# Handing time slots from TensorE to ScalarE and VectorE one at a time in a graph-convolution kernel

**Profiler page.** One profiled execution on the slowest core, in us unless ns is written; L12 is line 12 of the kernel. 1 busy time (PEld: TensorE's weight loads), 2 busy tenths in 40 slices (PEclk: granted clock), 3 DMA queues, 4 the chain that ended last, 5 costly groups with the idle time before them and its releaser, 6 DMA issues.

```text
span 2189.6 us, 24014 instructions
## 1 busy us (share of the span) xinstructions
PE 2048.5 (94%) x8612; PEld 1623.9 (74%) x8612; DVE 1648.9 (75%) x2309; ACT 685.0 (31%) x863; POOL 1377.9 (63%) x1060
## 2 busy tenths in 40 slices
PE   0849999999999999999999999999999999999998
PEld 0427778787887778877787777877788778888886
DVE  6697998499975999679984999759996678733333
ACT  0314332333333332233323332233322333222221
POOL 0105677576765766666775767757666667676665
PEclk9979999999999999999999999999999999999999
DMA  9645868576875868658685767758675455555554
GB/s 369 251 162 203 307 243 314 220 270 245 294 273 202 301 238 307 248 220 312 241 310 214 271 240 298 281 203 305 234 289 207 183 202 212 216 207 214 219 213 152
DMA packets 133685, 541.34 MB, mean 247 GB/s; under 512 B 15040, under 2 KB 15552, under 8 KB 119232
## 3 DMA queue, kind: packets, MB, share of 16 engines
q1 hardware_dynamic: 133568, 539.82, 66.1%
HBM read 405.54 MB, written 134.22 MB: 247 GB/s over the span
## 4 chain that ended last, share of the span: by engine, by line
PE 75%; DVE 19%; issue 3%; DMA 2%; ACT 1%; SPq 0%; POOL 0%; POOLq 0%; DVEq 0%
PE ps_y L309 18%; PE ps_y L310 18%; PE ps_y L311 18%; PE ps_out L335 5%; PE ps_out L338 5%; PE ps_out L337 5%; PE ps_out L336 5%; DVE rest L587 3%; DVE low L578 3%; DVE o_sb L636 3%; DVE xs L531 2%; DVE work L557 2%; DVE work L558 2%; DMA stage<-x_time_dram 1%; DVE y_lo L630 1%
## 5 line engine op out<-in xcount | busy, mean ns | idle before, releaser
L492 POOL TENSOR_TENSOR o_sb<-o_sb,x_nat 128x512 f32<-128x512 f32 x512 | 675.0, 1340 | 621.5 <-DVE o_sb L636 621.5
L309 PE MATMUL ps_y<-adj_hi,xt_hi 128*128 128x512 f32 x2048 | 818.5, 400 | 28.8 <-DVE adj_lo L595 28.7
L310 PE MATMUL ps_y<-adj_lo,xt_hi 128*128 128x512 f32 x2048 | 801.4, 391 | 0.0
L311 PE MATMUL ps_y<-adj_hi,xt_lo 128*128 128x512 f32 x2048 | 800.6, 391 | 0.0
L486 POOL TENSOR_TENSOR xt_lo<-xt_in,xt_hi 128x512 fp32r<-128x512 f32 x512 | 672.3, 1334 | 130.3 <-ACT xt_hi L446 129.3
L630 DVE TENSOR_TENSOR y_lo<-ps_y,y_hi 128x1024 fp32r<-128x1024 f32 x256 | 312.6, 1221 | 427.2 <-ACT y_hi L452 427.2
L452 ACT CAST y_hi<-ps_y 128x1024 fp32r<-128x1024 f32 x256 | 259.4, 1013 | 981.5 <-PE ps_y L311 981.3
L309 PEld LDWEIGHTS ps_y<-adj_hi,xt_hi 128*128 128x128 f32 x2048 | 388.1, 189 | 120.2 <-DVE adj_lo L595 29.2
L310 PEld LDWEIGHTS ps_y<-adj_lo,xt_hi 128*128 128x128 f32 x2048 | 387.5, 189 | 90.2 <-issue 9.0
L311 PEld LDWEIGHTS ps_y<-adj_hi,xt_lo 128*128 128x128 f32 x2048 | 386.3, 189 | 82.8
L636 DVE SCALAR_TENSOR_TENSOR o_sb<-ps_out,cb_sb,emb_sb 128x1024 f32<-128x1024 f32 x256 | 326.4, 1275 | 12.8 <-PE ps_out L338 12.8
(11 more groups left out here) (73 smaller groups left out, 965.3 us busy)
## 6 DMA issues: line engine op xcount, KB each, us to landing
xt_in<-xt_dram SPq DMA_DIRECT2D x256, 512.0 KB, 3.5
x_nat<-x_dram SPq DMA_DIRECT2D x256, 512.0 KB, 4.5
out_dram<-o_sb SPq DMA_DIRECT2D x256, 512.0 KB, 2.8
stage<-x_time_dram SPq DMA_DIRECT2D x112, 1024.0 KB, 7.8
stage<-x_dram SPq DMA_DIRECT2D x16, 1024.0 KB, 4.8
cw_sb<-cw_dram SPq DMA_DIRECT2D x1, 1024.0 KB, 7.9
cwa_sb<-cwa_dram SPq DMA_DIRECT2D x1, 1024.0 KB, 10.6
memT_sb<-mem_t_dram SPq DMA_DIRECT2D x1, 256.0 KB, 7.7
```

Of the source, the lines that this page charges most:

```text
L309: nc.tensor.matmul(o, xt_hi[:, g % XS, s, i, :], hi, start=i == 0, stop=False)
L310: nc.tensor.matmul(o, xt_hi[:, g % XS, s, i, :], lo, start=False, stop=False)
L311: last = nc.tensor.matmul(o, xt_lo[:, g % XS, s, i, :], hi, start=False, stop=i == NT - 1)
L492: nc.gpsimd.tensor_tensor(o_sb[:, g % OB, s, :], o_sb[:, g % OB, s, :], x_nat[:, g % XN, s, :], ALU.add).then_inc(row_done, 1)
```

**Timings so far.**

- Time, median of 3: 2192.21 us (2191.41 to 2193.02)
- Profiled execution: 2191.44 us, span 2189.6 us
- PE matmul busy: 2048.5 us (94%)
- DVE busy: 1648.9 us (75%)
- POOL busy: 1377.9 us (63%)
- ACT busy: 685.0 us (31%)
- Chain that ended last: PE 75%, DVE 19%, issue 3%, DMA 2%, ACT 1%
- Granted PE clock, mean: 0.984

**Computes.**

```python
B, C, N, T = (8, 128, 512, 64)
xw = jnp.einsum('bcnt,dc->bdnt', x, W_w) + W_b[None, :, None, None]
x_in = jnp.transpose(xw, (0, 3, 2, 1))
h = x_in.sum(axis=1)
e = h @ a_vec[:c] + jnp.transpose(h @ a_vec[c:], (0, 2, 1))
adj1 = jax.nn.softmax(jax.nn.relu(jnp.einsum('btnc,mc->bnm', x_in, memory) * scale), axis=-1)
adj2 = jax.nn.softmax(jax.nn.relu(jnp.einsum('bnc,bmc->bnm', h, h) * scale), axis=-1)
adj_f = jnp.stack([adj1, adj2], axis=-1) @ fc_w[0] + fc_b[0]
adj_w = jax.nn.softmax(e * cw + adj_f * cwa, axis=-1)
k = int(n * 0.8)                       # the 409 largest of each row of 512 stay
_, idx = jax.lax.top_k(adj_w, k)
mask = jnp.zeros_like(adj_w).at[bi, ni, idx].set(1.0)
adj = adj_w * mask
xh = jnp.einsum('bcnt,bnm->bcmt', xw, adj)
xh = jnp.einsum('bcnt,cd->bdnt', xh, theta)
out = jnp.einsum('bcnt,dc->bdnt', xh, conv_w) + conv_b[None, :, None, None]
return out * emb + skip                # skip = x
```

**Modification.** The semaphores `node_done`, `yl_ready`, `yh_ready`, `mix_done` and `scaled_ready` count slots and no longer pairs. The cast and the subtraction of y, and the scaling, become two instructions of 128 x 512 each in place of one of 128 x 1024, each with its own wait. The matmuls, the buffers and the program order of the engines' pieces stay.

```diff
@@ -299,8 +299,8 @@
             def node(g, s):
                 b = g // PAIRS
                 pe.wait_ge(xl_ready, 2 * g + s + 1)
-                if s == 0 and g >= YB:
-                    pe.wait_ge(yl_ready, g - YB + 1)
+                if g >= YB:
+                    pe.wait_ge(yl_ready, 2 * (g - YB) + s + 1)
                 o = ps_y[g % YB][:, s, :]
                 for i in range(NT):
                     if g % PAIRS == 0 and s == 0:
@@ -309,8 +309,7 @@
                     nc.tensor.matmul(o, xt_hi[:, g % XS, s, i, :], hi, start=i == 0, stop=False)
                     nc.tensor.matmul(o, xt_hi[:, g % XS, s, i, :], lo, start=False, stop=False)
                     last = nc.tensor.matmul(o, xt_lo[:, g % XS, s, i, :], hi, start=False, stop=i == NT - 1)
-                if s == 1:
-                    last.then_inc(node_done, 1)
+                last.then_inc(node_done, 1)
 
             def sum_columns(b):
                 if b + 1 < B:
@@ -325,18 +324,18 @@
 
             def channel_mix(g):
                 b = g // PAIRS
-                pe.wait_ge(yl_ready, g + 1)
-                if g >= 1:
-                    pe.wait_ge(scaled_ready, g)
                 if g % PAIRS == 0:
                     pe.wait_ge(colsum_split, b + 1)
                 for s in range(2):
+                    pe.wait_ge(yl_ready, 2 * g + s + 1)
+                    if g >= 1:
+                        pe.wait_ge(scaled_ready, 2 * (g - 1) + s + 1)
                     o = ps_out[:, s, :]
                     nc.tensor.matmul(o, p_split[:, 0, :], y_hi[:, g % YB, s, :], start=True, stop=False)
                     nc.tensor.matmul(o, p_split[:, 1, :], y_hi[:, g % YB, s, :], start=False, stop=False)
                     nc.tensor.matmul(o, p_split[:, 0, :], y_lo[:, g % YB, s, :], start=False, stop=False)
                     last = nc.tensor.matmul(o, pb_parts[:, :], colsum[:, b % 2, :], start=False, stop=True)
-                last.then_inc(mix_done, 1)
+                    last.then_inc(mix_done, 1)
 
             project_h(0)
             project_wh(0)
@@ -410,7 +409,7 @@
 
             def high_adj(a, i):
                 if a >= 2:
-                    act.wait_ge(node_done, PAIRS * (a - 1))
+                    act.wait_ge(node_done, 2 * PAIRS * (a - 1))
                 act.wait_ge(masked, a * NT + i + 1)
                 nc.scalar.copy(adj_hi[:, a % 2, i, :], prob[:, i, :]).then_inc(ahi_ready, 1)
 
@@ -442,14 +441,15 @@
                 if g < STEPS:
                     act.wait_ge(xt_landed[g % XT], 16 * (g // XT + 1))
                     if g >= XS:
-                        act.wait_ge(node_done, g - XS + 1)
+                        act.wait_ge(node_done, 2 * (g - XS + 1))
                     nc.scalar.copy(xt_hi[:, g % XS, :, :, :], xt_in[:, g % XT, :, :, :]).then_inc(xh_ready, 1)
 
             def split_y(g):
-                act.wait_ge(node_done, g + 1)
-                if g >= YB:
-                    act.wait_ge(mix_done, g - YB + 1)
-                nc.scalar.copy(y_hi[:, g % YB, :, :], ps_y[g % YB][:, :, :]).then_inc(yh_ready, 1)
+                for s in range(2):
+                    act.wait_ge(node_done, 2 * g + s + 1)
+                    if g >= YB:
+                        act.wait_ge(mix_done, 2 * (g - YB) + s + 1)
+                    nc.scalar.copy(y_hi[:, g % YB, s, :], ps_y[g % YB][:, s, :]).then_inc(yh_ready, 1)
 
             for g in range(2):
                 split_x(g)
@@ -487,8 +487,8 @@
 
             def add_skip(g):
                 pool.wait_ge(xn_landed[g % XN], 16 * (g // XN + 1))
-                pool.wait_ge(scaled_ready, g + 1)
                 for s in range(2):
+                    pool.wait_ge(scaled_ready, 2 * g + s + 1)
                     nc.gpsimd.tensor_tensor(o_sb[:, g % OB, s, :], o_sb[:, g % OB, s, :], x_nat[:, g % XN, s, :], ALU.add).then_inc(row_done, 1)
 
             for g in range(2):
@@ -626,14 +626,16 @@
                         take_wh1(r)
 
             def split_y(g):
-                dve.wait_ge(yh_ready, g + 1)
-                V.tensor_tensor(y_lo[:, g % YB, :, :], ps_y[g % YB][:, :, :], y_hi[:, g % YB, :, :], ALU.subtract).then_inc(yl_ready, 1)
+                for s in range(2):
+                    dve.wait_ge(yh_ready, 2 * g + s + 1)
+                    V.tensor_tensor(y_lo[:, g % YB, s, :], ps_y[g % YB][:, s, :], y_hi[:, g % YB, s, :], ALU.subtract).then_inc(yl_ready, 1)
 
             def scale_out(g):
-                dve.wait_ge(mix_done, g + 1)
                 if g >= OB:
                     dve.wait_ge(stored[g % OB], 16 * (g // OB))
-                V.scalar_tensor_tensor(o_sb[:, g % OB, :, :], ps_out[:, :, :], cb_sb[:, 0:1], emb_sb[:, None, :].to_broadcast([P, 2, N]), ALU.add, ALU.mult).then_inc(scaled_ready, 1)
+                for s in range(2):
+                    dve.wait_ge(mix_done, 2 * g + s + 1)
+                    V.scalar_tensor_tensor(o_sb[:, g % OB, s, :], ps_out[:, s, :], cb_sb[:, 0:1], emb_sb[:, :], ALU.add, ALU.mult).then_inc(scaled_ready, 1)
 
             for j in range(CHUNKS):
                 add_time(0, j)
```

**Predicted.** TensorE was taken to set the pace, losing 7.32 us per 250 us window to VectorE. Winning about 3.3 us a batch gives 20 us over some 6 batches, plus one to two at the end: 2171 us, range 2157 to 2187.

**Effect.** Change in run time: -0.89%.

The changed kernel takes 2172.23 us (2171.81 to 2175.9), the kernel before 2192.61 us beside it: a ratio of 0.9911, 95% interval 0.9899 to 0.9923, some 20 us faster. The profiled execution has a span of 2170.3 us where it was 2189.6.

A forecast was written before the change was run, and what follows sets the result against it.

The forecast's parts named there:

- the gain could lie only where VectorE is late: Main stretch: TensorE loses 7.32 us of a 250 us window waiting for VectorE; earlier hand-overs elsewhere free nothing.
- the column-sum hand-over and the two stretches were to win 20 us by shorter waits: Per batch, together about 3.3 us of the 7.3 us TensorE loses; over some 6 batches 20 us.
- The column-sum hand-over wins 1.0 us a batch.: In front of the scores, where TensorE waits 2.2 us per window for VectorE's column-sum split: 1.0 us won per batch.
- Matmuls at the lower clock count for nothing.: Matmuls after a wait, taking 0.43 us where 0.24 is usual, may become fewer; nothing was counted for them.
- Each of two stretches wins 1.6 us at its ends and pays 0.3 to 0.6 inside.: Per batch, each stretch where VectorE runs the chain: 1.6 us won at its ends, 0.3 to 0.6 paid inside.
- the 0.12 of the forecast: Price on VectorE: each split of a subtraction or scaling adds about 0.06 us, 0.12 us a step.
- About 1.0 us from the first slot's cast and subtraction, and 0.6 us from the mix starting after half of the scaling: Where VectorE is late: first-slot work overlaps TensorE's second slot, saving 1.0 us; the mix starts 0.6 us sooner.
- The end of the program wins one to two us.: At the program's end, one to two us more, beyond the 20 us from some 6 batches.
- The strongest way to the other side: splitting costs VectorE time and no wait shrinks, some 2201 us.: VectorE saturated for whole stretches: extra operations cost 0.2 us a step over eight steps per batch, about 2201 us.

**Why the prediction was right, and which of its terms were not.**

The main cause: TensorE, which sets the pace, waited at four places for VectorE, and the change lets VectorE hand over there sooner; everywhere else the steps are the same, 1672.7 and 1672.8 us. Of the 19.3 us of span, 8.3 lie at the hand-over of the column sums (which VectorE splits into a high and a low part once a batch) to the next batch's scores, 5.6 in the 14th to 16th step of a batch and 1.5 in its fourth, two stretches in which VectorE is behind, and 3.4 at the end of the program. The remaining 0.5 us lie ahead of the first mix, where both kernels do the same. The forecast was 2171 us in a range of 2157 to 2187, the time is 2172.23 us. That the gain could lie only where VectorE is late was right. That the sum came within some 1 us of the time was luck: the column-sum hand-over and the two stretches were to win 20 us by shorter waits, and won 10.3; 5.1 us of clock, counted at nothing, and a larger gain at the end made up most of the rest.

- *The column-sum hand-over wins 1.0 us a batch.* The wait in front of the scores fell from 2.19 to 1.65 us, some 0.53 us: y's earlier halves do nothing there, because the scaling waits for the mix, which ends later. With only the scaling split, this place won the same 8.3 us; with only y's cast and subtraction split it was 1.8 us longer than before.
- *Matmuls at the lower clock count for nothing.* This was the term that failed most. In three of six batches the scores behind the 2.19 us wait ran at half clock, 1.7 us longer each; after the 1.65 us wait none did. That is 5.1 of the 8.3 us, read from one profiled execution of each kernel. That this place alone is worth a whole change was shown by moving the column-sum split ahead of the scaling in the kernel before, with all pairs left as they were: 2171.07 us, the wait and the slow scores both gone.
- *Each of two stretches wins 1.6 us at its ends and pays 0.3 to 0.6 inside.* The mid-batch one won 0.8 us a batch (5.6 / 7), the early one 0.2 (1.5 / 7). In the mid-batch one the earlier of two waits, 0.92 us, went away, but the later one grew from 3.78 to 4.03 us. That fits the price of splitting, which was 0.20 us a step (two subtractions 1.20 us for 1.13, two scalings 1.32 for 1.19) and not the 0.12 of the forecast. In the early one the earlier addition on GpSimd slowed a VectorE operation from 0.74 to 1.41 us, which the forecast did not have; with the addition held back to the pair, this stretch won 2.6 us more.
- *About 1.0 us from the first slot's cast and subtraction, and 0.6 us from the mix starting after half of the scaling*, taken as two gains that add up. In the mid-batch stretch they do not. With only y's cast and subtraction by slots the kernel took 2193.06 us, no gain, with only the scaling by slots 2184.71 us, with both 2172.23 us; the waits of the mid-batch stretch were 0.5, 1.9 and 5.7 us shorter over the run. An early subtraction is lost when the scaling must wait for the whole mix, and an early half mix when VectorE is still at the subtraction: in a plain step, the two together bring the end of the scaling 0.84 us nearer to the start of the mix (2.82 us for 3.66), against the 1.6 us that the two gains make in sum.
- *The end of the program wins one to two us.* It won 3.4: the last mix waited 1.80 us for the scaling before it and now waits 0.31, its matmuls no longer ran on at 0.43 us, and the last scaling hands its halves on.
- *The strongest way to the other side: splitting costs VectorE time and no wait shrinks, some 2201 us.* The price is real and larger: with every instruction split, but each hand-over made for both slots, the kernel took 2212.55 us, 20.9 us slower than before; in that are longer waits (2.38 us in front of the scores) and more matmuls at the lower clock. Against that kernel, handing over by slots is worth 40 us. The gain came because the hand-overs outweighed the price, not because the price was small.

Open: why the same wait is followed by the lower clock in one batch and not in the next. Waits of 2.18 to 2.25 us did so in 3 of 6, 4 of 5 and 1 of 6 batches of three kernels, waits of 2.38 us in six of six, but a single one of 2.60 us did not; waits of 1.65 us did in none of 18. That the shorter wait keeps the clock up fits these counts; what decides between 2.2 and 2.6 us was not settled.

**What to carry to other kernels.**

Find the few steps at which the pacing engine waits, and ask of each which instruction stands last before its release on an engine that works in order: here one piece of work moved ahead of another on VectorE was worth as much (2171.07 us) as splitting every hand-over. Halving instructions along a chain of hand-overs must be judged as a whole where VectorE is behind: in the mid-batch stretch either half of the change alone saved 0.5 or 1.9 us of waits, both 5.7. The halves make VectorE busy for longer in any case, 62 us over the run here, and without the earlier hand-overs the kernel lost 20.9 us. A short wait of TensorE is dear when it brings the lower clock behind it, so look at the durations of the matmuls after a wait too, batch by batch and not by their mean.

**What the runs showed of the hardware that was not expected.**

- A wait of TensorE of only 2.2 us can be followed by matmuls at the lower of its two clock levels, 1.2 GHz in place of 2.4: two matmul pieces of the scores took 1.91 us for 1.10, in a stretch with a granted clock of 0.86 for 1.00. The Trainium skill, "TensorE: Matmul & The Clock Gate", section "What's actually happening", lists two states of the clock gate, half and full rate; the spacing of the 512-column matmuls, 0.43 and 0.23 us, agrees.
- Once the addition on GpSimd starts with the first slot, it runs when a VectorE operation with two inputs in SBUF begins, which then took 1.41 us where it took 0.74; with the addition held back until both slots were scaled, this one was at 0.74 again, and another row block's, beside GpSimd's work on x, went from 0.97 to 1.62 us, as before the change. Where the VectorE operation began first, it stayed at 0.74 us and GpSimd's addition took 1.66 us for 1.29. The search over 512 elements, with one input, stayed at 0.69 us (0.68 before). The Trainium skill, "SBUF — State Buffer", section "Who interferes with whom", says that a VectorE instruction with two SBUF inputs contends with a GpSimd instruction that reads SBUF, and one with a single input does not; the traces agree.
- Halving the subtraction out of PSUM made 2 x 0.691 us of 1.221 us. The Trainium skill, "VectorE: DVE Perf Modes", section on the TRN2 errata, gives for a source in PSUM 120 cycles and one for each element at 0.96 GHz, as an estimate 0.66 us for 512 elements and 1.19 us for 1024; both measured times are 0.03 us longer, and the same section's formula for an fp32 tensor_tensor addition, 151 cycles in place of 120, comes to an estimate of 0.69 and 1.22 us, which the traces agree with.
